# A second bank for the turned tiles, a third read-out buffer and an earlier front end in a four-layer graph network

**Profile.** The page is one execution under the profiler, slowest core; times in us unless marked ns, Lnnn a source line. Parts: engine busy times, 40 slices in busy tenths (PEclk is TensorE's granted clock), DMA queues, the critical chain, the costliest instruction groups (busy, mean ns, idle before and its releaser), DMA issues. The chain is left out here.

```text
span 1493.0 us, 27639 instructions
## 1 busy us (share of the span) xinstructions
PE 1249.5 (84%) x8473; PEld 878.1 (59%) x8473; DVE 1217.4 (82%) x2351; ACT 608.2 (41%) x967; POOL 503.1 (34%) x273
## 2 busy tenths in 40 slices
PE   6399989998899999899989866688779787978554
PEld 3288878887788888788866655433233233323122
DVE  6989979986888888677764547789898999989996
ACT  6545545553011111222222362447545634663432
POOL 0000000000932222122100001377766857676882
PEclk9699999999899999999989988799999999999998
DMA  7389989995688888587765446487767867777882
GB/s 260 106 312 355 351 298 347 351 349 210 246 283 295 294 292 293 201 268 256 245 225 180 156 158 225 150 272 270 251 226 254 301 212 260 254 256 258 264 305 83
DMA packets 99964, 379.58 MB, mean 254 GB/s; under 512 B 11948, under 2 KB 25014, under 8 KB 91702
## 3 DMA queue, kind: packets, MB, share of 16 engines
q1 hardware_dynamic: 95720, 376.72, 73.2%
q10 hardware_dynamic: 4176, 2.10, 0.5%
HBM read 342.56 MB, written 36.21 MB: 254 GB/s over the span
## 5 line engine op out<-in xcount | busy, mean ns | idle before, releaser
L611 POOL TENSOR_TENSOR s2T<-feat,adjt 128x1024 f32<-128x1024 f32 x128 | 382.5, 2989 | 333.3 <-DVE feat L634 174.8
L444 PE MATMUL PS<-mT,idf 128*128 128x512 f32 x510 | 255.0, 630 | 107.5 <-DVE mT L647 107.5
L654 DVE TENSOR_TENSOR_SCAN y<-PS,state,s2T 128x1024 f32<-128x1024 f32 x128 | 300.0, 2344 | 24.7 <-ACT PS L536 24.7
L444 PEld LDWEIGHTS PS<-mT,idf 128*128 128x128 f32 x510 | 92.8, 195 | 259.7 <-DVE mT L647 173.3
L536 ACT ACTIVATE PS<-y2b,Aneg 128x1024 f32<-128x1024 f32 (+1 forms) x128 | 141.8, 1116 | 155.1 <-DVE y L654 153.7
L647 DVE TENSOR_TENSOR mT<-y,adjt 128x1024 f32<-128x1024 f32 x127 | 166.9, 1314 | 11.7 <-PE PS L444 11.7
L1673 DVE SCALAR_TENSOR_TENSOR adjt<-adjt 128x1024 f32<-128x1024 f32 (+1 forms) x96 | 157.6, 1642 | 16.6 <-DVE xn L1684 7.5
L1187 PE MATMUL PS<-y,s1T 128*128 128x262 f16 x1024 | 136.2, 281 | 30.5 <-DVE y L1541 23.0
L1399 ACT ACTIVATE rstd<-mv,sc 128x1 f32<-128x1 f32 x96 | 28.3, 295 | 310.7 <-DVE mv L1679 310.7
L1384 ACT ACTIVATE mT<-PS 128x1024 fp8e4<-128x1024 bf16 x128 | 124.3, 1024 | 24.5 <-PE PS L1173 24.2
L1264 PE MATMUL PS<-y,s1T 128*128 128x256 f16 x1024 | 129.2, 290 | 0.0
(11 more groups left out here) (238 smaller groups left out, 1676.0 us busy)
## 6 DMA issues: line engine op xcount, KB each, us to landing
adjt<-scratch_bc SPq DMA_DIRECT2D x256, 512.0 KB, 4.7
adjt<-in_adj_dram SPq DMA_DIRECT2D x32, 2048.0 KB, 10.5
adjt<-in_adj_dram SPq DMA_DIRECT2D x32, 1024.0 KB, 5.1
mT<-scratch_mT SPq DMA_DIRECT2D x64, 512.0 KB, 4.5
adjt<-in_adj_dram SPq DMA_DIRECT2D x64, 512.0 KB, 4.7
scratch_mT<-mT SPq DMA_DIRECT2D x32, 512.0 KB, 10.7
scratch_s1T<-s1T SPq DMA_DIRECT2D x32, 512.0 KB, 9.1
s1T<-scratch_s1T SPq DMA_DIRECT2D x32, 512.0 KB, 3.6
```

What stands on the lines that cost most here:

```text
L444: ins = p.matmul(PS[:, sums_at(h) + b, :], idf[:], hC[i % NHC][:, b * BANK:(b + 1) * BANK], start=False, stop=(n == DS - 1))
L611: g.tensor_tensor(dBu[:, i % 2, :], half(dtu4, a, h), BC[:, i % NB, 0, :], ALU.mult).then_inc(S["m_dBu"], 1)
L654: v.tensor_tensor_scan(hh[:, i % 4, :], decay(i), dBu[:, i % 2, :], state[:, i:i + 1], ALU.mult, ALU.add).then_inc(S["m_h"], 1)
```

**Old kernel.**

| what | value |
|---|---|
| time, median of 3 runs | 1504.27 us (1502.78 to 1505.53) |
| the profiled execution's own time | 1494.77 us |
| its span | 1493.0 us, mean granted TensorE clock 0.948 |
| busy: PE / DVE / ACT / POOL | 1249.5 / 1217.4 / 608.2 / 503.1 us |
| 770 to 945 us (most of pass d): PE / DVE busy of 175 us | 139.75 / 95.63 us, granted clock 0.90 |
| 960 to 1493 us (state-space part): PE / DVE / ACT / POOL busy of 533 us | 397.20 / 484.19 / 258.96 / 375.58 us, granted clock 0.96 |
| scan (line 654), product with C (line 647), mean of one | 2344 ns, 1314 ns |

**Computes.**

```python
h = relu(adj @ x @ gcn_w + gcn_b)                 # "fourth stage" in the kernel
h = layernorm(h) * ln_g + ln_b
xc, z = split(h @ w_in)
u = silu(causal_conv4(xc) + conv_b)
dbc = u @ w_xp
dt = softplus(dbc[:, :8] @ w_dt + b_dt);  B = dbc[:, 8:24];  C = dbc[:, 24:]
dA = exp(dt[:, :, None] * -exp(A_log));   dBu = dt[:, :, None] * B[:, None, :] * u[:, :, None]
hst = dA[t] * hst + dBu[t];  ys[t] = hst @ C[t]   # scan over 4096 rows
y = (ys + u * D_skip) * silu(z) @ w_out
x = layernorm(x + y)                              # then layer 4, folded into the last norm
```

**Patch.** Pass d: a turned tile goes to PSUM bank 2 or 3 by the parity of the tile (before: always bank 2), so a transpose waits for the copy of the tile before the last one; the check of the matrix (`check`) stands ahead of the tile's product tail on VectorE (before: between the statistics and the reciprocal of the tile before).

State-space part: `ta`, `xn` and `xTt` become views of one buffer `room`, whose first 1024 columns serve as a third buffer `hC`; the products of steps 0 and 1 of a chunk wait for one sum more. The first steps are 6 and not 8, the front end's blocks stand at other steps, the store of B and C (SYNC_AHEAD) is issued at step 20 and not 23, the two logarithms are one of twice the length, and both sign changes stand at step 27. The reciprocals of the norm (`roots`) move from the first steps of the tail to `behind`.

```diff
-        ta = sb("ta", [P, 2, 2 * COLS], F32)
+        room = sb("room", [P, 4 * COLS + 2 * D + 2 * P], F32)
+        ta = room[:, 0:4 * COLS].rearrange("p (k n) -> p k n", k=2)
+        xn = room[:, 4 * COLS:4 * COLS + 2 * D].rearrange("p (k d) -> p k d", k=2)
+        xTt = room[:, 4 * COLS + 2 * D:].rearrange("p (k d) -> p k d", k=2)
...
-        hC = [m[:, a, :].bitcast(F32) for m in (mT,) for a in range(2)]
+        hC = [mT[:, 0, :].bitcast(F32), mT[:, 1, :].bitcast(F32), room[:, 0:T]]
...
-        PE_AHEAD = {8: range(8), 10: range(8, 16), 12: range(16, 18), 14: range(18, 20), 16: range(20, 22), 18: [22], 20: [23], 26: [24], 27: [25], 29: [26], 30: [27]}
-        ACT_AHEAD = {11: [0], 13: [1], 15: [2], 17: [3], 19: [4], 21: [5], 23: [6], 24: [7, 8], 25: [9, 10], 26: [11, 12], 30: [13]}
+        PE_AHEAD = {6: range(8), 9: range(8, 16), 12: range(16, 18), 14: range(18, 20), 16: range(20, 22), 18: [22], 20: [23], 26: [24, 25], 29: [26], 30: [27]}
+        ACT_AHEAD = {10: [0], 13: [1], 15: [2], 17: [3], 19: [4], 21: [5], 23: [6], 24: [7, 8], 25: [9, 10], 26: [11], 27: [12], 31: [13]}
...
-        SYNC_AHEAD = 23
+        SYNC_AHEAD = 20
...
-        EARLY = 8
+        EARLY = 6
...
-                        ch.begin(a, 4 * NH)
+                        ch.begin(a, 3 * NH + 1)
...
+                    elif h == 0:
+                        s.wait_ge(S["m_dt"], c * NH + NH)
+                        s.wait_ge(S["m_bcS"], c * 16 + (CR["m_bcS"] + 16))
+                        passed(s)
+                        ch(s.activation(lnw, halves(dtu4, a), ACT.Ln))
                     else:
-                        if h == 0:
-                            s.wait_ge(S["m_dt"], c * NH + NH)
-                            s.wait_ge(S["m_bcS"], c * 16 + (CR["m_bcS"] + 16))
-                        passed(s)
-                        ch(s.activation(lnw[:, h, :], w, ACT.Ln))
-                        passed(s)
-                        s.activation(w, w, ACT.Identity, bias=1.0, scale=-1.0).then_inc(S["m_sp"], 1)
-                        if h == NH - 1:
-                            ch.end()
+                        for h in range(NH):
+                            w = half(dtu4, a, h)
+                            passed(s)
+                            s.activation(w, w, ACT.Identity, bias=1.0, scale=-1.0).then_inc(S["m_sp"], 1)
+                        ch.end()
...
-                return {8: lambda: scaled(c, a, 0, TPC // 2), 9: lambda: scaled(c, a, TPC // 2, TPC), 10: lambda: store(c, a)}
+                return {7: lambda: root(c), 8: lambda: scaled(c, a, 0, TPC // 2), 9: lambda: scaled(c, a, TPC // 2, TPC), 11: lambda: store(c, a)}
...
-                    early({1: lambda: ahead(14, c + 1, a + 1), 7: lambda: root(c)})
+                    early({1: lambda: ahead(14, c + 1, a + 1)})
...
-                v.wait_ge(S["m_y"], c * PER + (i + 1))
-                v.tensor_tensor(hC[i % NHC], hh[:, i % 4, :], BC[:, i % NB, 1, :], ALU.mult).then_inc(S["m_hC"], 1)
+                v.wait_ge(S["m_y"], c * PER + (i + (2 if i in (0, 1) else 1)))
+                v.tensor_tensor(hC[n % NHC], hh[:, i % 4, :], BC[:, i % NB, 1, :], ALU.mult).then_inc(S["m_hC"], 1)
...
+            def behind(c, a):
+                return {6: lambda: roots(c, a)}
...
-                    early({1: lambda: (gated(c, a, NH - 1), ahead(1, c + 1, a + 1)), 5: norms, 6: roots})
+                    early({1: lambda: (gated(c, a, NH - 1), ahead(1, c + 1, a + 1)), 5: norms})
...
-            def turn(st, t, par):
+            def turn(st, t, par, before):
 
                 p.wait_ge(S[st + "_x1" if st == "b" else st + "_x"], t + 1)
-                if st != "c":
-                    p.wait_ge(S[st + "_xTe"], t)
-                bank = 2 if st == "d" else 4
+                if before is not None:
+                    p.wait_ge(S[st + "_xTe"], before)
+                bank = 2 + par if st == "d" else 4
                 p.transpose(PS[:, bank, 0:P], xn[:, par, :], idf[:]).then_inc(S[st + "_xTp"], 1)
...
-                        turn(st, it - 2, par % 2)
+                        turn(st, it - 2, par % 2, it - 3 if st == "d" and (static is None or static >= 4) else None)
...
-                    s.activation(h2T[:, bass.ds(t * P + 3, P)], PS[:, 2, 0:P], ACT.Identity, scale=lng[:, 0:1], bias=lnb[:, 0:1]).then_inc(S["d_xTe"], 1)
+                    s.activation(h2T[:, bass.ds(t * P + 3, P)], PS[:, 2 + par, 0:P], ACT.Identity, scale=lng[:, 0:1], bias=lnb[:, 0:1]).then_inc(S["d_xTe"], 1)
...
-                if static == 0:
-                    check("d", 0, 0)
+                check("d", it, par)
...
-                norm("d", tb[:, 0:D], xn[:, par, :], par, it + 1, (lambda: check("d", it + 1, 1 - par)) if static != NT - 1 else None).then_inc(S["d_x"], 1)
+                norm("d", tb[:, 0:D], xn[:, par, :], par, it + 1).then_inc(S["d_x"], 1)
```

More of the change, by code:

```diff
@@ L162, in build @@
         rstd = sb("rstd", [P, 2], F32)
-        xTt = sb("xTt", [P, 2, P], F32)
         state = sb("state", [P, NH * DS], F32)
-        xn = sb("xn", [P, 2, D], F32)
         flag = sb("flag", [P, 1], I32)
@@ L664, in steps, with roots @@
                         hooks[i]()
+            def roots(c, a):
+                ct.begin(a, 3)
+                ct.k = 2
+                v.wait_ge(S["m_std"], c + 1)
+                ct(v.reciprocal(rstd8[:], rstd8[:]))
+                for t in range(TPC):
+                    ins = v.tensor_scalar(nb8[:, t:t + 1], mv8[:, t, 0:1], rstd8[:, t:t + 1], -1.0, ALU.mult, ALU.mult)
+                ins.then_inc(S["m_r"], 1)
+                ct.end()
+            def behind(c, a):
+                return {6: lambda: roots(c, a)}
             def tail(c, a, more, early):
@@ L723, in mamba_vector @@
                 return ahead(part, 0, 0)
-            chunks(v, ahead, NH, steps, tail, c0)
+            chunks(v, ahead, NH, steps, tail, c0, behind)
             ct.close(NCH + 1)
@@ L1202, in step @@
                 if static is None or 2 <= static < NT + 2:
-                    turn("b", it - 2, par)
+                    turn("b", it - 2, par, it - 2)
                 if static is None or static < NT:
```

**Predicted.** VectorE was taken to bound the state-space part, one step every 3.44 us; in the fourth stage TensorE idles. 1504.3 - 38 - 12 = 1454 us, put at 1456 us for some return of waits, range 1444 to 1476.

**After the run.** The kernel now needs 3.7% less time.

| | before | after |
|---|---|---|
| time, median | 1504.3 us (1502.78 to 1505.53) | 1449.05 us (1445.75 to 1450.82) |
| ratio, 95% interval | 1 | 0.9631 (0.961 to 0.9651) |
| the profiled execution's own time, its span | 1494.77, 1493.0 us | 1450.82, 1448.9 us |
| mean granted TensorE clock | 0.948 | 0.951 |

The medians are 55 us apart, the two profiled executions 44 us: the profiled execution of before was 9.5 us shorter than the median and is none of the timed ones. The sections on the experiments and on the prediction take this up.

The account below looks back on a forecast made before the run.

Parts of the forecast that it names:

- Three places per chunk hold VectorE up, and the third buffer takes the waits for sums away: State-space part, three chunks preparing the next: VectorE falls behind its 3.44 us beat at three places; late read-out sums delay two.
- The third buffer and the blocks' new places absorb nearly all of the 7.0 us that each chunk loses behind TensorE's two blocks: State-space part, first two places: a third buffer and blocks three steps apart should absorb nearly all of 7.0 us per chunk.
- The wait of 5.7 us at the logarithm goes in full: State-space part, third place: earlier DMA and one long logarithm between decays remove all 5.7 us of the scan's wait.
- The wait at the chunk boundary stays: State-space part, each chunk boundary: the wait stays, since that product still wants its predecessor but one summed.
- 3 x 12.7 = 38 us from the state-space part: State-space part: 12.7 us saved in each of three chunks, 38 us in all.
- 12 us from pass d: Fourth stage: of TensorE's 35 us idle, 12 us saved by the second bank and a tail about 0.8 us shorter.
- The start of the sum: Whole kernel: the forecast savings of 38 and 12 us were subtracted from 1504.3 us.
- The forecast's way to a slower kernel: Earlier block makes sums fall over three buffers behind, 3 us lost per chunk; check stalls fourth stage's tail: 1514 us; slower 0.04.

**Why the prediction was nearly right, and what it missed.**

The kernel was forecast at 1456 us with a range of 1444 to 1476; it took 1449.05 us, where it had taken 1504.3 us. The main cause of the gain is in the state-space part, where VectorE is the engine that sets the pace, one step in 3.44 us: it now stops less often. That part went from 537.7 us to 507.9 us in the traces, 29.8 us. Of this, 17.6 us are the scan's waits at the logarithm, which went in full, and 15.0 us are six of nine waits of the product with C for an earlier sum; 2.5 us were lost again to longer waits for decays. Pass d, the graph convolution ahead of it, gave the other 15.3 us (190.1 to 174.8 us).

- *Three places per chunk hold VectorE up, and the third buffer takes the waits for sums away.* Right. With two buffers and all other changes kept, the stage was 15.1 us longer, with 12 waits for a sum where three buffers leave 3. The blocks at their old places with three buffers were not measured.
- *The third buffer and the blocks' new places absorb nearly all of the 7.0 us that each chunk loses behind TensorE's two blocks.* This step failed. Of 3 x 7.0 = 21 us, 8.4 us stayed, now as waits of the scan for its decay: 1.63, 3.55 and 3.17 us in the three chunks, where such waits had been 5.9 us in all. The forecast looked at TensorE's sums only. ScalarE runs in order too: its SiLU for the next chunk waited up to 3.75 us for the end of TensorE's block and then held the next decay back by 3.7 us with its two table loads. Moving the SiLUs one step later took these waits out, yet saved only 3.3 us, because in two chunks a product then waited 0.64 and 0.81 us for its sum, at a price of 2.50 and 2.75 us. So in those chunks the end of TensorE's block is late for both paths, and reordering ScalarE alone does not help.
- *The wait of 5.7 us at the logarithm goes in full.* Right, in all three chunks. With the store of B and C three steps later, and so the DMA that frees the logarithm's buffer, the scan waited 4.0 to 4.3 us again; with two logarithms and the sign changes in one place 1.6 to 2.0 us. The Trainium skill ("ScalarE: Activation LUTs", section "What ACT_TABLE_LOAD costs") gives 1283 ns for a load and 2.66 us for a switch with the drain; the load took 1.28 us here and the next activation began 1.29 us after the load's start, so on this chain a switch cost 1.3 us, about half of the page's total, and here the measurement decides.
- *The wait at the chunk boundary stays.* Right: 0.86 to 1.42 us of idle time, 2.5 us with the stretch, at all three boundaries.
- *3 x 12.7 = 38 us from the state-space part.* The two traces give 29.8 us, and the 8.4 us of the failed step are the difference. When only pass d was changed, the state-space part, then the old code, took 544.1 us and not 537.7 us in the trace; against that one the gain is 36.2 us. Which of the two is typical stays open; the medians (1485.2 us with pass d alone, 1449.05 us with all, in two jobs) speak for the larger. The price of one wait (idle time and stretch, 2.5 us) was added up rightly but not understood: it is fixed by GpSimd's product, which starts meanwhile and holds VectorE's up. There a shortened wait gives nothing back, and a wait of 0.29 us costs the same 2.5 us. Two such near waits stood in the second trace of the old code and not in the first.
- *12 us from pass d.* 15.3 us in the traces, and 13.2 us when pass d alone was changed (1498.4 to 1485.2 us). The mechanism was right: TensorE's wait for the copy (26.6 us) went, and the wait for the normalised tile grew from 15.0 to 28.5 us. With one bank again and the check left in its new place, pass d was 10.8 us longer; that is the second bank, and 4.5 us remain for the check. The tile's tail is 0.8 us shorter, as forecast. What the forecast left out is the clock: TensorE's idle time in the pass fell by 11.3 us, close to the 12 us, and the same 1047 matmuls took another 4.0 us less, at a granted clock of 0.92 for 0.89. What raised the clock no run isolates.
- *The start of the sum.* The forecast subtracted from the median, 1504.3 us, what it read in a trace 9.5 us shorter than that. The traces fell by 44 us and the medians by 55 us (by 49 us from the 1498.4 us that the kernel before took in another job). That the forecast came within 7 us is partly luck: its 50 us were 6 us too many for the traces, its start was 6 us above what the other jobs gave, and the two errors offset each other.

The forecast's way to a slower kernel, sums more than three buffers behind after the earlier block, did not occur: no product waited for a sum behind a block, and the only waits for a sum left are the three at the chunk boundaries.

**What to carry to other kernels.**

When blocks of look-ahead work are moved on one in-order engine, follow them through every engine that stands behind them: a third buffer freed the sums, and the evictions of the same blocks became the next wait. Read a wait together with the length of the instruction behind it; where the sum of the two is constant, something else sets the price (here a product on GpSimd that starts first), and the wait has to be short enough that the other does not start first. And hold the span of the profiled execution against the timed median before subtracting rows of one from the other.

**What the runs showed of the hardware.**

A VectorE product of two SBUF tensors (1.21 us when nothing holds it) that starts just after GpSimd's (2.35 us) has begun ends 1.1 us behind it, and the profile shows it up to 3.42 us long; when VectorE comes first it keeps 1.21 us and GpSimd takes 3.07 us. Whichever starts first is not slowed: where VectorE's product was released 0.02 us after GpSimd's had begun, it took 2.2 us longer. The scan, with one of its tensors in PSUM, took 2.35 us beside GpSimd. That is the exclusive lock of the Trainium skill ("SBUF — State Buffer", section "SBUF: two separate sides") as rows of this kernel show it.

Between Exp and Ln a table load stood in each direction here (1.28 us each). The Trainium skill ("ScalarE: Activation LUTs", section "Table sets: the hidden batching unit") names a set that holds both; the trace shows that the loads in this kernel did not use it for both.
